# Unread matmuls on TensorE in the idle stretches of a vision tower's first slot

**Trace summary.** How to read it: one execution, slowest core, us unless ns; L and a number is a source line. 1 busy time by engine, 2 the same in 40 slices (tenths; PEclk the granted TensorE clock), 3 DMA queues, 4 the chain that set the end, 5 groups by cost and what they waited for, 6 DMA issues and landing times.

```text
span 619.1 us, 12761 instructions
## 1 busy us (share of the span) xinstructions
PE 501.6 (81%) x4600; PEld 417.4 (67%) x4600; DVE 487.7 (79%) x1661; ACT 301.9 (49%) x628; POOL 198.4 (32%) x294
## 2 busy tenths in 40 slices
PE   0055869999999999999999999999999999794910
PEld 0043637978796869787878787878787878582800
DVE  7658288979998899889987998799878787644197
ACT  1231426465656555555555655555565555352233
POOL 7572550074107410733074207330610101000034
PEclk9995769999999999999999999999999999897775
DMA  6331414042404330333133212421131211111025
GB/s 266 116 110 26 121 52 104 2 114 76 121 2 108 82 95 28 95 96 92 31 85 106 75 48 67 107 73 33 52 87 51 55 55 50 70 24 47 0 97 174
DMA packets 46476, 47.85 MB, mean 77 GB/s; under 512 B 5328, under 2 KB 42832, under 8 KB 46160
## 3 DMA queue, kind: packets, MB, share of 16 engines
q1 hardware_dynamic: 39504, 40.77, 23.5%
q10 hardware_dynamic: 6912, 6.29, 3.6%
HBM read 11.13 MB, written 6.29 MB: 28 GB/s over the span
## 4 chain that ended last, share of the span: by engine, by line
PE 59%; DVE 27%; issue 7%; ACT 4%; DMA 1%; ACTq 1%; DVEq 1%; POOL 0%; POOLq 0%
PE stage L975 37%; DVE row_max L888 7%; PE s L1072 5%; PE s L1100 5%; PE pv L1119 4%; PE s L1097 4%; PE stage L969 3%; PE s L1069 2%; DVE xt_lo L870 2%; DVE s L896 2%; DVE row_inv L913 1%; DVE xo L928 1%; DVE tok_t L415 1%; DVE tok_x L415 1%; ACT xn L499 1%
## 5 line engine op out<-in xcount | busy, mean ns | idle before, releaser
L753 ACT ACTIVATE probs<-s 128x512 f32<-128x512 f32 x192 | 108.9, 600 | 63.4 <-PE s L1100 61.3
L975 PE MATMUL stage<-xt_hi,w_hi 128*128 128x256 f32 x320 | 98.2, 307 | 9.1 <-DVE xt_lo L870 6.3
L484 POOL TENSOR_TENSOR ln<-mv,eps 128x2 f32<-128x2 f32 x32 | 11.2, 352 | 282.6 <-DVE mv L478 282.6
L975 PE MATMUL stage<-xt_hi,w_lo 128*128 128x256 f32 x320 | 93.1, 291 | 0.0
L975 PE MATMUL stage<-xt_lo,w_hi 128*128 128x256 f32 x320 | 92.9, 290 | 0.0
L888 DVE TENSOR_REDUCE row_max<-s 128x2 f32<-128x512 f32 x128 | 83.1, 685 | 11.0 <-PE s L1072 10.0
L1072 PE MATMUL s<-k_stack,q_stack 96*128 96x256 bf16 (+1 forms) x512 | 74.4, 256 | 11.3 <-DMA k_stack<-k_parts 6.3
L724 ACT ACTIVATE gate<-stage,gate_b 128x256 f32<-128x256 f32 x96 | 40.3, 472 | 80.1 <-PE stage L975 80.1
L896 DVE CUSTOM_DVE_ANT_0 s<-s,mask_qk 128x128 f32<-128x128 f32 x256 | 65.5, 326 | 13.5 <-issue 13.4
L975 PEld LDWEIGHTS stage<-xt_hi,w_hi 128*128 128x128 f32 x320 | 63.8, 199 | 13.3 <-issue 10.2
L1100 PE MATMUL s<-q_stack,k_stack 98*128 98x256 bf16 (+1 forms) x512 | 72.6, 247 | 0.0
(11 more groups left out here) (128 smaller groups left out, 1203.1 us busy)
## 6 DMA issues: line engine op xcount, KB each, us to landing
q_stack<-q_parts SPq DMA_DIRECT2D x96, 128.0 KB, 2.9
k_stack<-k_parts SPq DMA_DIRECT2D x48, 128.0 KB, 2.6
k_stack<-k_parts ACTq DMA_DIRECT2D x48, 128.0 KB, 3.2
tok_x<-x_in SPq DMA_DIRECT2D x8, 512.0 KB, 3.3
hidden<-tok_x SPq DMA_DIRECT2D x64, 64.0 KB, 2.1
out<-xo SPq DMA_DIRECT2D x16, 256.0 KB, 2.1
spill<-hidden SPq DMA_DIRECT2D x8, 256.0 KB, 3.1
q_stack<-spill SPq DMA_DIRECT2D x2, 1024.0 KB, 5.6
```

Of the source, the lines that this page charges most:

```text
L753: act.activation(probs[:, n % PROB_RING, :], s2[:, n % 2, :], ACT.Exp, scale=SCALE)\
L975: last = pe.matmul(dst, lhs, rhs, start=(n == 0), stop=(n == len(terms) - 1))
```

**Timings so far.**

| | before |
|---|---|
| time, median of 3 | 619.32 us (618.68 to 621.39) |
| profiled execution | 621.09 us, its span 619.1 us |
| TensorE matmul busy | 501.6 us (81%) |
| VectorE busy | 487.7 us (79%) |
| ScalarE busy | 301.9 us (49%) |
| GpSimd busy | 198.4 us (32%) |
| chain that ended last | PE 59%, DVE 27%, issue 7%, ACT 4% |
| mean granted TensorE clock | 0.936 of full |

**Computes.**

```python
def reference(x, ...):                                  # x: 16 x 256 x 256 x 1
    h = _L0_tok_ref(x, ...)                             # 3 Haar levels, bands weighted by softmax, inverse
    h = h + _L0_attn_ref(_layernorm(h), Wq, Wk, Wv, Wo)
    h = h + _L0_ffn_ref(_layernorm(h), wf, uf, bf, ...)
    return h

def _L0_attn_ref(x, Wq, Wk, Wv, Wo):                    # per image: 256 tokens, 16 heads of 16
    q, k, v = (einsum('oi,bsi->bso', W, x) for W in (Wq, Wk, Wv))      # then split into heads
    score = einsum('bhnd,bhmd->bhnm', q, k) * Dh ** -0.5
    attn = softmax(where(causal, score, -inf))
    out = einsum('bhnm,bhmd->bhnd', attn, v)            # heads joined again
    return einsum('oi,bsi->bso', Wo, out)

def _L0_ffn_ref(x, ...):                                # the 16 images are the time steps
    ft = sigmoid(xt @ wf.T + c @ uf.T + bf); it = sigmoid(...); gt = tanh(...)
    c = ft * c + it * gt
    return tanh(einsum('tbi,oi->tbo', x, wo) + c_final @ uo.T + bo)
```

**Modification.** TensorE gets a helper that issues matmuls of 128x128 by 512 columns in bf16 into the second PSUM bank of `s2`. Nobody reads them: the bank is first used for scores of the next pass, which overwrite it. Nine are issued when the first image has landed, ahead of the transposes of slot 0; twenty behind V of slot 0; and one behind each of the twelve S1 banks of slot 0. Nothing else changes.

```diff
+            def keep_clock(count):
+
+                for _ in range(count):
+                    pe.matmul(s2[:, 1, :], ident_b[:, :], mask_qk[:, :].unsqueeze(1).to_broadcast([P, 4, P]), start=True,
+                              stop=True, skip_group_check=True)
+
...
+            pe.wait_ge(hidden_in[0], HIDDEN_DMAS)
+            keep_clock(9)
+
             def slot_pe(now):
                 for name, n, slot in now.steps(PE_ORDER):
                     if name == "S1":
                         if slot.front:
                             max_scores(slot, n)
+                            if slot.t == 0:
+                                keep_clock(1)
...
                     elif slot.has(name):
                         job_matmuls(slot, name)
+                        if name == "V" and slot.t == 0:
+                            keep_clock(20)
```

**Outcome.** Change in run time: -0.35%.

| | before | with the change |
|---|---|---|
| time, median of 19 runs each | 620.21 us (617.4 to 622.2) | 617.88 us (615.17 to 619.62) |
| ratio | | 0.9965, 95% interval 0.995 to 0.9979 |
| profiled execution | 621.09 us, span 619.1 us | 619.62 us, span 617.6 us |
| mean granted clock, profiled execution | 0.936 | 0.944 |

The kernel is 0.35% faster, 2.2 us of 620 (0.35% of 620.21), with an interval of 1.3 to 3.1 us.

A forecast was written before the change was run, and what follows sets the result against it. It took half-clock TensorE matmuls on the chain as the cost, with VectorE pacing slot 0's score banks. Savings of 1.0, 0.9 and 2.2 us sum to 4.1, taking 619.3 to 615.2 us, range 612.5 to 619.5.

The forecast's parts named there:

- Slot 1's Q and K, counted as 2.2 us: Slot 1's Q and K matmuls: full clock saves 5.38 - 3.10, about 2.2 us, in full, as everything behind hangs on them.
- The score banks of slot 0, counted as 0.9 us: Slot 0's score banks, where VectorE sets the pace: 0.9 of its 1.20 us idle from 56 to 62 us saved.
- the case of no gain: Clock stays low all the same: fillers between slot 0's score banks add about 2.5 us, giving 623.8 us; slower 0.07.
- The earlier start of the banks, counted as 1.0 us: Before slot 0's score banks: earlier stacking transfers save 1.0 of the 1.73 us that VectorE waits for S1_0.
- most of the gain in slot 0's Q and K would not pass on: Slot 0's Q and K: nearly 2.4 us saved on TensorE hardly passes on, as DOTS waits for GpSimd's wavelet.
- The shift should stay: Later slots: without fillers, TensorE is the chain's main engine there, so the time gained earlier should stay.
- The strongest way to slower: Slot 0, clock low: twenty fillers hold TensorE some 2 us past S1_0's data, bank fillers add 2.5; 623.8 us, slower 0.07.

**Why 4.1 us were predicted and 2.2 came.**

**The cause of the gain: full clock at slot 1's Q and K.** The unread matmuls behind slot 0's score banks (the twelve) bring TensorE's clock back before the 24 matmuls of slot 1's Q and K, which then take 3.1 us instead of 4.8 on the mean. The table shows it with every variant: the length of these 24 matmuls, the time from the copy of slot 0's maxima rows to that of slot 1's (ScalarE, L734), which contains them, and the time of the kernel against that of before. The nine stand ahead of slot 0's transposes, the twenty behind its V.

| kernel | traces | slot 1's Q and K, us | copy to copy, us | time as a share of before |
|---|---|---|---|---|
| before | 4 | 4.61 to 5.38 | 31.22 to 31.92 | 1 |
| nine and twenty, no twelve | 1 | 4.62 | 31.23 | 1.0004 (0.9991 to 1.0018) |
| twelve alone | 1 | 3.12 | 30.11 | 0.9994 (0.9975 to 1.0012) |
| twenty and twelve, no nine | 1 | 3.11 | 29.64 | 0.9974 (0.9957 to 0.9991) |
| the change: all | 2 | 3.11 to 3.12 | 29.81 to 30.52 | 0.9965 (0.995 to 0.9979) |
| nine, 32 behind V, twelve | 1 | 3.11 | 29.61 | 0.9967 (0.9953 to 0.9981) |
| the change, and more in slot 1 | 1 | 3.12 | 28.42 | 0.9951 (0.9935 to 0.9967) |

Without the twelve the gain is gone, so they are needed. That they suffice is not shown: alone they gave no gain clear of noise, though their trace has Q and K at full clock. There the banks began at half clock, six unread matmuls stood on the chain instead of three, and the banks took some 0.5 us longer. Whether filler ahead of them is needed stays open, as the interval of the twelve alone overlaps that of the kernel with twenty and twelve.

**Slot 1's Q and K, counted as 2.2 us: too large.** This is a step that failed. I took 5.38 us from the one trace of before and 3.10 from the next slot, and let the difference pass in full. 3.1 is right, but the other three executions of before showed 4.61, 4.61 and 4.62; the mean of four is 4.81, so the saving is about 1.7 us. The clock's rise is not tied to the program: two executions of the changed kernel had slot 0's Q and K at 0.69 of full clock and at 1.00. The Trainium skill, page "TensorE: Matmul & The Clock Gate", section "Part 1: The HAM clock gate", says that the number of slow matmuls at the start of one and the same kernel varies from run to run, and advises "don't fit to a specific cold count". These traces agree for matmuls further on in a kernel: 4.61 to 5.38 us for the same 24 in four executions of an unaltered one.

**The score banks of slot 0, counted as 0.9 us: nothing.** This is the other step that failed. VectorE reduces these twelve banks of scores one after the other. I read VectorE's idle time there as the price of half clock, and did not put the fillers' own time on the path except in the case of no gain. From VectorE's first reduction to the end of its last, the banks took 12.68 us before (49.97 to 62.65) and 12.53 to 12.65 in three more traces of before, 12.41 in one trace of the change (49.17 to 61.58) and 12.73 in the other (47.98 to 60.71). With the twelve left out and the rest kept it was 12.64. In the change's first trace it took 3.17 us from bank 4's first matmul to bank 7's, instead of 2.60, as three fillers of 0.43 us stand on the chain at half clock; from there to the end of the banks 4.48 instead of 5.32, at full clock. Cost and gain nearly cancel. Whether VectorE alone would pace these banks at full clock throughout stays open: no run held the clock there from beginning to end.

**The earlier start of the banks, counted as 1.0 us: about right, as a mean of two.** They began at 49.17 and 47.98 us with the change, against 49.97, 49.85, 49.83 and 49.70 before: 1.3 us on the mean, 0.7 and 1.9 in the two traces. That the mean came near 1.0 us is in part luck, as the two differ by more than that. That most of the gain in slot 0's Q and K would not pass on was right: in VectorE's order, dot products on GpSimd's wavelet stand between the splits of Q and K, and the wavelet hardly moved (it ended at 42.45 to 42.85 us in the four traces of before, at 42.41 and 42.30 with the change).

**"The shift should stay": not borne out in full.** I let what is gained up to slot 1 reach the end, as TensorE leads the chain from there. Those three terms come to 1.3 + 0.1 + 1.7 = 3.1 us, the upper end of the interval of 1.3 to 3.1 that was measured. Of the 1.9 us that are missing, 1.3 lie in the two steps that failed, less 0.3 that the earlier start gave beyond its 1.0, and about 0.9 were lost behind slot 1's Q and K. The start of the copy of each slot's maxima rows (L734), read from four traces of before and two of the change, follows the shift:

| slot | before, mean of four | change, mean of two | earlier by |
|---|---|---|---|
| 1 | 94.80 us | 92.17 us | 2.6 us |
| 15 | 532.82 us | 531.68 us | 1.1 us |

Two traces are few, and the four of before alone spread over 2.2 us at slot 15. Other traces lose too: the twelve alone were 1.5 us ahead of the mean of before at the copy of slot 1's rows and 0.8 at that of slot 15's, the twenty and twelve without the nine 1.8 ahead and then 0.1 behind. But the one without the twelve kept its 1.2 us (1.1 at slot 15). Of what is given back, one piece is seen in one trace. In the change's first trace the clock was at half from before 79 us until after 90, in the later score banks of slot 1, and the way from the end of slot 1's Q and K to the copy of its maxima rows took 27.03 us, against 26.24 to 26.43 in the four traces of before. In the second trace, where the clock was back sooner (0.63 for 83 to 90 us), it took 26.33 us, as before. With unread matmuls in slot 1 too, it took 24.93 us, and the kernel 0.49% less than before (0.33% to 0.65%); whether that is better than the change is not shown, as the intervals overlap. The loss behind slot 2 was not isolated.

**The strongest way to slower** (the clock stays low, the twenty hold TensorE past the data of the first bank, and the twelve add 2.5 us) did not come. With the twenty TensorE still waited 2.61 us for that data; with 32 no wait was left, and even then the time was under that of before (0.9967). Of the twelve, three stood on the chain, 1.29 us in all.

**What to carry to other kernels.**

Matmuls that nobody reads can pay where they raise the clock ahead of a stretch of TensorE work that stands on the chain (here 0.35% of the time). Placed between short steps at half clock they stand on the chain themselves, at twice their price (0.43 us each instead of 0.22). Price them at the lower clock, and count the gain from several executions of the kernel before, as one trace shows one position of the clock's rises and falls. A lead in an early stretch need not reach the end: measure it there.

**What the runs showed of the hardware.**

- The granted clock reads 1.00 for 36 to 41.5 us in the kernel before, while slot 0's 24 matmuls took 5.51 us there, against 3.1 at full clock. The 24 were 0.21 us apart, and 0.12 where they ran at full clock. So up to its first change in this trace the column does not tell the level; the spacing of the matmuls does.
- The clock fell while TensorE was still at work, not only across an idle stretch: in the kernel before, TensorE was busy 1.63 of the 4 us from 79 to 83 us, with no idle stretch over 1.22 us, and behind that the clock was at 0.50.
- One and the same kernel has other mean clocks in other executions. In the 19 runs with the change the mean granted clock lay between 0.944 and 0.957 and the time between 615.17 and 619.62 us, with a correlation of -0.64 between the two.
